# Products with unread results in TensorE's waits, at the beginning and the end of a decoder layer

### What does this kernel compute?

```python
# 1. a recurrent attention over chunks of 64, 32 heads of 16; five 512x512 float32 projections
r, k, v, g = xr @ Wr.T + br, xk @ Wk.T + bk, xv @ Wv.T + bv, silu(xg @ Wg.T + bg)
y = att @ vv + rr @ state * wb          # per chunk
x = x + (groupnorm(y) * ln_g + ln_b) * g @ Wo.T + bo
# 2. cross attention: 32 query heads, 8 heads of keys and values, 128 keys
x = x + softmax(q @ k.T / 4) @ v
# 3. feed-forward in bfloat16 with block-wise 8-bit rounding: 512 -> 2048 -> 512
h = layernorm(x); h = quant(h) @ quant(W1).T + b1; h = gelu(h)
x = x + (bf16(x) + (quant(h) @ quant(W2).T + b2))
```

### Which lines change?

Two helpers of TensorE multiply constants into a bank, each product with start and stop set, so that it overwrites what was there. Eight products of the identity with itself are put into the list at the beginning, ahead of `project_out(0)`. At the end 62 products of `w2q` with itself are put at ten places between the calls for the last two sequences, some of them behind new waits on semaphores of ScalarE and VectorE. Nothing reads what they write. Nothing else differs.

```diff
+            def products_unread(bank, count):
+                for _ in range(count):
+                    e.matmul(bank[:, :], w2q[:, 0, 0:P], w2q[:, 0, :], start=True, stop=True)
+
+            def products_of_masks(bank, count):
+                for _ in range(count):
+                    e.matmul(bank[:, 0:P], ident[:, :], ident[:, :], start=True, stop=True)
...
             project("k", 1, bank_b, "dve")
+            products_of_masks(rtb(0), 8)
             e.wait_ge(sem("dve_yz"), 1)
             project_out(0)
...
             turn_out(30)
+            products_unread(rtb(0), 4)
             scores_x(31, 0)
             e.wait_ge(sem("dve_nm"), 31)
+            products_unread(bank_o, 6)
             values_x(31, 0)
             scores_x(31, 1)
...
             up(30, 0, bank_a)
+            products_unread(rtb(0), 6)
             e.wait_ge(sem("dve_rd"), 32)
             turn_out(31)
             e.wait_ge(sem("dve_ze0"), 31)
             up(30, 2, bank_a)
             e.wait_ge(sem("dve_ze1"), 31)
             up(30, 3, bank_b)
+            products_unread(rtb(0), 6)
+            e.wait_ge(sem("act_rs_f"), 96)
+            products_unread(rtb(0), 6)
+            e.wait_ge(sem("dve_hchain"), 156)
+            products_unread(rtb(0), 6)
+            e.wait_ge(sem("dve_hchain"), 158)
+            products_unread(rtb(0), 6)
+            e.wait_ge(sem("dve_hq"), 32)
+            products_unread(rtb(0), 8)
             e.wait_ge(sem("dve_ze3"), 31)
             up(31, 1, bank_b)
...
             down(30, 0)
             down(30, 1)
+            products_unread(rtb(0), 4)
+            e.wait_ge(sem("dve_gq0"), 32)
+            products_unread(rtb(0), 10)
             e.wait_ge(sem("dve_o"), 31)
             down(31, 0)
             down(31, 1)
```

### What did one profiled run look like?

How to read it: one execution, slowest core, us unless ns; L and a number is a source line. 1 busy time by engine, 2 the same in 40 slices (tenths; PEclk the granted TensorE clock), 3 DMA queues, 4 the chain that set the end, 5 groups by cost and what they waited for, 6 DMA issues and landing times.

```text
span 1295.5 us, 34513 instructions
## 1 busy us (share of the span) xinstructions
PE 1218.2 (94%) x13318; PEld 781.1 (60%) x13352; DVE 1095.3 (85%) x1912; ACT 813.6 (63%) x1580; POOL 645.0 (50%) x703
## 2 busy tenths in 40 slices
PE   4789999999999999999999999999999999999864
PEld 4556666566666566667656566665666666566421
DVE  7898988997988878888888888888898888888875
ACT  3566666566666666667666665666676665666541
POOL 7867355555455444554544454453446544454332
PEclk9899999999999999999999999999999999999987
DMA  8655132222223321222223123232212123321222
GB/s 290 168 150 151 37 78 60 58 63 62 66 69 73 73 65 36 64 71 62 65 74 74 41 50 78 54 73 74 73 45 60 47 59 73 86 63 41 57 53 61
DMA packets 137330, 97.08 MB, mean 75 GB/s; under 512 B 108112, under 2 KB 110160, under 8 KB 136400
## 3 DMA queue, kind: packets, MB, share of 16 engines
q1 hardware_dynamic: 137168, 94.87, 29.0%
HBM read 37.16 MB, written 8.39 MB: 35 GB/s over the span
## 4 chain that ended last, share of the span: by engine, by line
PE 80%; DVE 6%; issue 4%; DMA 4%; ACT 3%; SPq 1%; POOL 1%; POOLq 0%; ACTq 0%; DVEq 0%
PE bank_b L746 16%; PE bank_a L746 8%; PE bank_y L805 8%; PE bank_a L736 7%; PE bank_y L869 6%; PE rt L820 5%; PE rt L833 5%; PE bank_o L839 5%; PE bank_b L860 4%; PE rt L770 4%; PE bank_a L860 3%; PE bank_o L797 2%; PE bank_y L789 2%; PE bank_y L784 1%; PE rt L811 1%
## 5 line engine op out<-in xcount | busy, mean ns | idle before, releaser
L5017 POOL TENSOR_TENSOR gmem<-gmem,unit_g 128x1024 bf16<-128x1024 bf16 x64 | 126.8, 1982 | 240.1 <-DVE unit_g L2099 240.1
L2046 DVE TENSOR_REDUCE negm<-rt 128x16 f32<-128x2048 f32 x64 | 146.5, 2289 | 13.5 <-PE rt L820 12.7
L3740 ACT ACTIVATE pT<-rt 128x2048 f32<-128x2048 f32 x64 | 120.0, 1875 | 40.9 <-PE rt L833 24.7
L805 PE MATMUL bank_y<-w_Wo,yT 128*128 128x512 f32 x256 | 118.9, 608 | 5.3 <-issue 3.7
L869 PE MATMUL bank_y<-w2q,gmem 128*128 128x512 bf16 x478 | 114.5, 388 | 9.1 <-DMA gmem<-gmem 5.9
L746 PE MATMUL bank_a<-mix_r,w_Wr 128*128 128x128 f32 x1024 | 121.6, 277 | 0.7 <-POOL mix_r L4976 0.6
L746 PEld LDWEIGHTS bank_a<-mix_r,w_Wr 128*128 128x128 f32 x1024 | 117.2, 192 | 7.3 <-issue 5.6
L746 PEld LDWEIGHTS bank_b<-mix_k,w_Wk 128*128 128x128 f32 x1024 | 118.4, 193 | 4.4 <-issue 4.4
L746 PE MATMUL bank_b<-mix_g,w_Wg 128*128 128x128 f32 x1024 | 120.1, 276 | 0.0
L746 PE MATMUL bank_b<-mix_k,w_Wk 128*128 128x128 f32 x1024 | 119.9, 275 | 0.0
L746 PEld LDWEIGHTS bank_b<-mix_g,w_Wg 128*128 128x128 f32 x1024 | 117.4, 192 | 2.2 <-issue 1.0
(11 more groups left out here) (262 smaller groups left out, 2798.3 us busy)
## 6 DMA issues: line engine op xcount, KB each, us to landing
qx<-qdense SPq DMA_DIRECT2D x64, 224.0 KB, 3.3
context<-ctx SPq DMA_DIRECT2D x32, 384.0 KB, 3.6
xin<-x SPq DMA_DIRECT2D x32, 256.0 KB, 4.0
gmem<-w SPq DMA_DIRECT2D x16, 512.0 KB, 4.6
out<-x SPq DMA_DIRECT2D x32, 256.0 KB, 2.5
vp<-vz SPq DMA_DIRECT2D x32, 128.0 KB, 3.4
odense<-oT SPq DMA_DIRECT2D x128, 32.0 KB, 2.0
pT<-Wv SPq DMA_DIRECT2D x1, 1024.0 KB, 8.8
```

What stands on the lines that cost most here:

```text
L805: done = e.matmul(bank_y[:, :], yT[:, c, :], wt["Wo"][:, c, :], start=(c == 0), stop=(c == KT - 1))
L2046: e.tensor_reduce(negm[:, 0:H].rearrange("p (g a j) -> p g j a", g=4, a=2)[:, :, 2 * i:2 * i + 2, :], rt[:, :].rearrange("p (g j a s) -> p ...
L3740: e.activation(pT[:, :, :].rearrange("p g n -> p (g n)"), rt[:, :], ACT.Exp, scale=float(D) ** -0.5).then_inc(sem(f"act_ex{i}"), 1)
L5017: e.tensor_tensor(blocks(half), blocks(half), per_block(unit[f"g{i}"], 32), ALU.mult).then_inc(sem(f"pool_gsc{i}"), 1)
```

### How fast was the old version?

| what | value |
|---|---|
| median of 3 executions | 1293.15 us |
| lowest, highest | 1292.49, 4381.29 us |
| the profiled execution's own time | 1297.33 us |
| span of its profile | 1295.5 us |
| mean granted clock of TensorE | 0.986 |
| busy share of PE, DVE, ACT, POOL | 94%, 85%, 63%, 50% |
| granted clock, 54 to 56, 56 to 58, 58 to 60, 66 to 68 us | 1.00, 0.94, 0.50, 1.00 |
| granted clock, 1236 to 1238, 1240 to 1242, 1250 to 1252 us | 1.00, 0.50, 1.00 |
| granted clock, 1266 to 1270, 1274 to 1276, 1284 to 1286 us | 0.50, 1.00, 0.50 |
| PE busy on each of the last two groups of scores (L833, 8 products), from 1238.99 and 1245.08 us | 2.09 us |
| DVE busy, 80 to 100 us | 19.72 of 20 us |

### Did it help?

Run time stayed within half a per cent, down by 0.39%.

| | before | changed |
|---|---|---|
| median of 13 executions each | 1293.48 us | 1288.68 us |
| lowest, highest of the change | | 1286.88, 1292.02 us |
| the profiled execution's own time | 1297.33 us | 1292.02 us |
| span of its profile | 1295.5 us | 1290.2 us |
| mean granted clock | 0.986 | 0.995 |

The ratio is 0.9961, 95% interval 0.9949 to 0.9972: 5.0 us faster (3.6 to 6.6), where the medians differ by 4.8 us. The first execution of the kernel before took 4381.29 us, the other twelve 1291.96 to 1296.94 us. The profiled execution of the change is the slowest of its 13, so its trace shows more of what can go wrong than the median does.

The account below looks back on a forecast made before the run. TensorE was taken to bound the steady middle, where nothing is gained; held clock at both ends saves 2.5 + 3.5 + 0.8 + 1.8 = 8.6 us off 1293.15, giving 1284.5 us, range 1279.5 to 1291.5.

Parts of the forecast that it names:

- The beginning: Output projection of the first sequence, 6.56 to 3.69 us at full clock: 2.9 us, of which 2.5 us passed on.
- The end: From around 1240 us to the last product, held clock saves 3.5 + 0.8 + 1.8 = 6.1 us.
- the first part: Around 1240 us: two groups of scores, one of values and some products going down at full clock, 3.5 us saved.
- the second: At 1270 us, the four products going up, which took 1.87 us at the lower clock: 0.8 us saved.
- the last: Last sixteen products going down: the last eight start near 1287.0 and end near 1288.8 instead of 1290.6, 1.8 us saved.
- The other side: Clock stays at 0.50 though TensorE is kept busy; added products finish about 0.7 to 1 us late, kernel about 1296 us.

### Why was the prediction right in kind, and too large?

The forecast was 1284.5 us, 8.6 us less than before, and the kernel took 1288.68 us, 5.0 us less; measured again it gained 3.8 us. The cause was right; the gain was forecast at about twice what was measured.

**What saves the time.** The main cause of the gain is TensorE's granted clock, as forecast. At both ends TensorE waits for chains of other engines, the clock falls to 0.50, the level of 1.2 GHz, and what comes next runs at half rate. Multiplying constants in the wait keeps it at 1.00, 2.4 GHz. With the new waits kept and all products with unread results left out, the kernel took 0.9997 of the time before (0.9984 to 1.0011), and the projection by Wo at the beginning took 6.64 us; with the products it takes 3.67. The products of the beginning alone gave 0.9986, those of the end alone 0.9986, both together 0.9961 and 0.9971. The Trainium skill, in TensorE: Matmul & The Clock Gate, What's actually happening, says that a monitor of the engine's recent activity gates the clock between these two levels; the traces agree, with 0.50 behind the waits and 1.00 in the same places when they are filled.

**The beginning, forecast at 2.5 us.** The forecast counted a projection that speeds up from 6.56 to 3.69 us, less a discount because VectorE is nearly full behind it. The projection did speed up, to 3.67 us. Two things made it worth less. First, in all four traces in which, of the waits at the beginning, only this one was filled, the clock fell in the next open gaps instead, at about 70 us, where it had been 1.00 in the three traces without: the projection by Wg took 5.20 us instead of 3.84. Second, 6.56 us was a costly case: with the same wait left open it took 6.64 us in a second trace and 5.37 us in a third. From the first head variance to the third turning of x the three traces without these products took 26.9, 26.2 and 25.2 us, the four with them 24.8 to 25.1. That is 1.1 us on average. Alone, the beginning measured 1.8 us (0.3 to 3.4). A full VectorE from 80 us on is not what took the rest: the changed kernel was 1.8 us ahead of the kernel before at 77 us, and 1.8 us at 235 us.

**The end, forecast at 3.5 + 0.8 + 1.8 = 6.1 us. This is the step that failed, in size.** The forecast took 3.5 us for scores, values and products going down from 1240 us on, 0.8 us for the products going up at 1270 us, and 1.8 us for the last sixteen going down, as if TensorE's savings passed to the end. With the products at the end alone the kernel gained 1.8 us (0.3 to 3.4). Counted from the turned maxima of the last sequence (L827), in us; the three are the kernel before, the beginning alone and the waits alone, the four are the change twice, the end alone, and the change with more places filled:

| start of (or end, in the last row) | three traces without products at the end, mean | four traces with them, mean | saved so far |
|---|---|---|---|
| last group of values | 13.03 | 10.78 | 2.25 |
| last outputs turned (L851) | 20.15 | 18.54 | 1.61 |
| first products going up, last sequence | 33.31 | 31.55 | 1.75 |
| first of the last sixteen going down | 47.24 | 45.20 | 2.03 |
| end of the last product | 52.88 | 50.35 | 2.52 |

So by these averages the first part was 1.6 us and not 3.5, the second with what follows 0.4 and not 0.8, the last 0.5 and not 1.8. The whole stretch took 51.8 to 54.2 us in the three and 49.2 to 51.3 us in the four, so the split into parts is rough. Of the 2.25 us, 0.6 us went again after the last values, because other work became the later one there. These are pieces of the chain of work that ended last, in the kernel before and then in the changed one (start us, us, what):

```profile
1249.93 1.04 PE bank_o L839 x8
...
1251.00 0.61 ACT oT L3756
...
1251.62 0.55 SPq L260
```

```profile
1246.89 0.70 DVE hz L2140
...
1247.61 1.20 SPq L293
...
1248.90 0.55 SPq L260
```

Before, the chain came from TensorE's values over ScalarE to SyncE. In the change ScalarE had these outputs ready at 1247.78 us, but SyncE was in the middle of an issue of 1.20 us for the hidden values of the sequence before, which VectorE had just finished, and took the outputs up at 1248.90. The wait was 1.1 us in all four traces with the products at the end. With the beginning alone changed, ScalarE was the later one, as before, and SyncE went on at once. So a chain through ScalarE and VectorE, which TensorE's clock does not shorten, ends last there; this is read from traces and not shown by a run. Letting SyncE take the outputs first cost 3.7 us against the change, since TensorE's list wants the other transfer first. Much of the rest of the difference is the trace that was read: before's profiled execution took 1297.33 us, 3.9 us above the median of that kernel, and its tail of 54.2 us was the longest of the three without products (51.8 and 52.6 in the others). The last sixteen products took 6.51 us in it and 4.80 us in the change's trace, nearly the forecast 1.8 us less; but they took 5.20 us with the same untouched end and the beginning changed alone, and 5.21 us with the waits alone. Where the clock rises again within a group varies from execution to execution, by more than a microsecond. The Trainium skill, in the same page and section, says that the monitor runs free of the kernel, so that the point of the switch varies; the 6.51, 5.20 and 5.21 us agree.

**What the forecast did not have: new falls.** The fall at 70 us is told above. At 1214 us, in gaps that were there before and had cost nothing, the clock fell in both traces of the change, and in that with SyncE's calls exchanged. From the last head variance (L797) to the turned maxima (L827) that stretch took 26.0 to 26.2 us instead of 24.0, so about 2.1 us. The timeline of PE, the kernel before and then the change:

```profile
1212.41 1.12 PE L797 MATMUL bank_o<-yT,masks 128*128 128x512 f32 x2
...
1236.41 0.30 PE L827 MATMUL bank_o<-masks,negm 128*128 128x128 f32 x1 [1.49 <-issue]
```

```profile
1209.12 1.12 PE L797 MATMUL bank_o<-yT,masks 128*128 128x512 f32 x2
...
1235.28 0.30 PE L827 MATMUL bank_o<-masks,negm 128*128 128x128 f32 x1 [1.49 <-issue]
```

With the end alone and with the waits alone the clock fell there too, at a cost of 0.1 us; in the kernel before and with the beginning alone it did not fall. Of the 13 executions of the change the five with a mean clock of 0.998 or more took 1286.9 to 1287.5 us, the other eight 1288.2 to 1292.0. In the second measurement the two groups overlap: three executions with such a clock took 1287.2 to 1288.7 us, the other nine 1288.0 to 1294.4. And filling these gaps too, with 19 more products, brought the clock to 1.00 all through and the ratio only to 0.9973 (0.9963 to 0.9984). So the link between the clean clock and the short time may run the other way: an execution whose transfers come in time has fewer gaps. By 77 us those products had saved 1.8 us more than the change. In the one trace of that kernel 1.2 us went at about 135 us, where TensorE waited 1.44 us for a transfer for which the change did not wait. Why the median shows no gain is open.

**The other side.** The forecast's way to a slower kernel, 1296 us, was that the clock stays down although TensorE multiplies. That did not happen in any trace.

### What carries over to other kernels?

Where a wait that can't be shortened stands ahead of matmuls on the path, filling it with products of constants into a free bank can buy back up to half of the time of what follows. Here that was 3.8 to 5.0 us of 1293. At the end of this kernel the products were spread by new waits so that they end before the data comes; no run here shows what they cost without those waits. Before such a change is priced, take several traces of the kernel before: one projection behind a fall of the clock took 5.37 us in one trace and 6.64 us in another, and one tail differed by 2.4 us. After it, look where the clock falls next, and at what queue the earlier work now meets.

### What did the runs show of the hardware that was not expected?

- A gap that leaves the clock at 1.00 in one trace brings it to 0.50 in another: 26.2 against 24.0 us for the same stretch near 1214 us, in kernels whose lists agree there.
- Holding the clock in one gap moved the fall to the next: at about 70 us in all four traces with the first gap filled and that one open, in none of the three with the first gap left open.
- In the steady middle, with nothing changed, single late transfers move everything by more than 1 us. This is the timeline of PE in the kernel before:

```profile
785.95 1.15 PE L820 MATMUL rt<-context,qdense 32*128 32x256 f32 x16 [1.73 <-DMA context<-ctx]
```

Of the other seven traces four have no wait there and three a wait of 0.45 to 0.54 us, and each of them gained 1.2 to 1.7 us on the kernel before in that stretch, from 764 to 803 us. With the end alone changed, the last head variance began at 1209.51 us, 2.9 us earlier than in the kernel before, although nothing ahead of it differs. A difference of 1 us between two traces is therefore no evidence on a change; the medians average over such differences.
